# Moving a store, a remainder and edge-block work within one group of a Strassen graph layer

### What does this kernel compute?

```python
agg = jax.ops.segment_sum(x[src], dst, num_segments=50000)
h = jax.nn.relu((x + agg) @ W1 + b1)
y = x + jax.nn.relu(h @ W2 + b2)
out = (y - mean(y)) / sqrt(var(y) + 1e-5)     # over the 512 values of a row
```

### What does the change do?

The store of a group moves from the end of ACT's body of the next group to the body after that, right behind `seed_y` (and once behind the loop for the group before the last). The remainder of B22 goes behind those of T1 and T2 on DVE, and M3 gets a wait for it. On POOL the further gathers of side 1 move behind `last_remainders`. On DVE, only the base window and the first further window of side 0 stay ahead of the sums for C12 and C22; the rest of them come behind.

```diff
-LO11, LO21, LO22, LO_T1, LO_T2 = range(1, 6)
+LO11, LO21, LO_T1, LO_T2, LO22 = range(1, 6)
 # POOL
-            def gather_more(g, n):
-                for s in range(UNITS):
-                    first_further(pool, s, g, n, gather)
+            def gather_more(s, g, n):
+                first_further(pool, s, g, n, gather)
...
                 gather_base(g + 1)
                 last_sums(g)
-                gather_more(g + 1, n)
+                gather_more(0, g + 1, n)
                 last_remainders(g)
+                gather_more(1, g + 1, n)
 # ACT
             def body(g, shape, then, after, first_group=False):
                 seed_y(g)
+                if not isinstance(g, int) or g > 1:
+                    store(g - 2, FULL)
                 if then:
                     seed_hT(0, g + 1)
...
                 if not first_group:
                     normalise(g - 1, FULL, (2, 3))
-                    store(g - 1, FULL)
...
             for_groups(act, body)
+            store(groups - 2, FULL)
             normalise(groups - 1, LAST, range(TILES))
             store(groups - 1, LAST)
 # DVE
                 nc.vector.tensor_tensor(t2, ps_hT[1][:, :], t1, ALU.subtract).then_inc(diff_ready, 1)
-                nc.vector.tensor_tensor(op_lo[:, B22], ps_hT[1][:, :], op_hi[:, B22].bitcast(F32),
-                                        ALU.subtract).then_inc(op_lo_ready, 1)
                 wait_alone(dve, diff_ready, 2 * g + 2)
                 for b, t, hi in ((T1, t1, HI_T1), (T2, t2, HI_T2)):
                     dve.wait_ge(op_hi_ready, 7 * g + hi)
                     nc.vector.tensor_tensor(op_lo[:, b], t, op_hi[:, b].bitcast(F32),
                                             ALU.subtract).then_inc(op_lo_ready, 1)
+                nc.vector.tensor_tensor(op_lo[:, B22], ps_hT[1][:, :], op_hi[:, B22].bitcast(F32),
+                                        ALU.subtract).then_inc(op_lo_ready, 1)
...
                 hidden(g, C11)
                 if then:
-                    first_windows(0, g + 1, n)
+                    place(0, g + 1)(sides[0].base, g + 1)
+                    with dve.If(n[0] > 0):
+                        place(0, g + 1)(sides[0].more[0], uses_so_far(dve, 0, 0, g + 1), 1)
                 sum_c12(g)
                 sum_c22(g)
+                if then:
+                    first_further(dve, 0, g + 1, n, place(0, g + 1), 1)
 # PE
                 pe.wait_ge(z_seeded, g + 1)
+                pe.wait_ge(op_lo_ready, 5 * g + LO22)
                 strassen(g, M3, Z, False)
```

More of the change, by code:

```diff
@@ L515, in _ @@
             n = further_windows(pool, 0)
-            gather_more(0, n)
+            for s in range(UNITS):
+                gather_more(s, 0, n)
             gather_rest(0, n)
@@ L521, in _ @@
             last_sums(0)
-            gather_more(1, n)
+            gather_more(0, 1, n)
             last_remainders(0)
+            gather_more(1, 1, n)
             round_(1, factors=False)
```

### Where does the old version spend its time?

The page is one execution under the profiler, slowest core; times in us unless marked ns, Lnnn a source line. Parts: engine busy times, 40 slices in busy tenths (PEclk is TensorE's granted clock), DMA queues, the critical chain, the costliest instruction groups (busy, mean ns, idle before and its releaser), DMA issues.

```text
span 2535.2 us, 64815 instructions
## 1 busy us (share of the span) xinstructions
PE 2390.6 (94%) x15279; PEld 2138.2 (84%) x15280; DVE 2045.6 (81%) x3645; ACT 1784.7 (70%) x3333; POOL 1107.9 (44%) x1386
## 2 busy tenths in 40 slices
PE   4788999999999999999999999999999999999997
PEld 3787888888888888888888888888888888888886
DVE  5678888888888888887888888888888888888886
ACT  3456677767777777777777777777777777777775
POOL 5344544545444444444444434434434434434433
PEclk7899999999999999999999999999999999999999
DMA  5444454545545444444444444444444444444442
GB/s 148 120 125 149 155 177 139 175 149 166 165 145 174 140 166 149 150 164 149 152 162 150 153 161 151 153 160 151 155 157 157 149 157 159 147 157 163 144 157 101
DMA packets 200957, 386.87 MB, mean 153 GB/s; under 512 B 56232, under 2 KB 56232, under 8 KB 200896
## 3 DMA queue, kind: packets, MB, share of 16 engines
q1 hardware_dynamic: 125856, 207.98, 24.5%
q10 hardware_dynamic: 52096, 103.45, 10.9%
q0 software_dynamic: 22960, 74.96, 10.3%
HBM read 284.23 MB, written 102.83 MB: 153 GB/s over the span
## 4 chain that ended last, share of the span: by engine, by line
PE 61%; DVE 11%; issue 10%; ACT 10%; ACTq 4%; DVEq 2%; DMA 1%; SPq 0%; POOLq 0%; POOL 0%
PE ps_g L1009 29%; PE ps_c L1009 24%; PE ps_hT L1009 8%; ACT rows L638 6%; DVE raw L861 3%; DVE raw L858 3%; ACT ps_c L594 2%; DVE rows L902 2%; ACTq L646 2%; DVE ps_c L887 1%; DVEq L278 1%; DVE ps_c L893 1%; ACT ps_c L612 1%; ACTq L287 1%; ACT hid_hi L611 1%
## 5 line engine op out<-in xcount | busy, mean ns | idle before, releaser
L1009 PE MATMUL ps_c<-op_hi,w_hi 128*128 128x256 f32 x2744 | 787.6, 287 | 78.0 <-ACT ps_c L594 31.1
L1009 PE MATMUL ps_c<-op_lo,w_hi 128*128 128x256 f32 x2744 | 765.2, 279 | 0.0
L1009 PE MATMUL ps_c<-op_hi,w_lo 128*128 128x256 f32 x2744 | 764.3, 279 | 0.0
L1009 PEld LDWEIGHTS ps_c<-op_hi,w_hi 128*128 128x128 f32 x2744 | 517.7, 189 | 135.1 <-ACT ps_c L594 49.4
L1009 PE MATMUL ps_g<-w_hi,hid_hi 128*128 128x512 f32 x1564 | 614.0, 393 | 1.5 <-DVE hid_lo L872 1.5
L1009 PE MATMUL ps_g<-w_hi,hid_lo 128*128 128x512 f32 x1564 | 615.1, 393 | 0.0
L1009 PE MATMUL ps_g<-w_lo,hid_hi 128*128 128x512 f32 x1564 | 611.9, 391 | 0.0
L1009 PEld LDWEIGHTS ps_c<-op_lo,w_hi 128*128 128x128 f32 x2744 | 519.1, 189 | 11.1
L1009 PEld LDWEIGHTS ps_c<-op_hi,w_lo 128*128 128x128 f32 x2744 | 519.3, 189 | 0.0
L623 ACT ACTIVATE hid_hi<-ps_c 128x512 fp32r<-128x512 f32 x294 | 165.6, 596 | 360.3 <-PE ps_g L1009 293.3
L872 DVE SCALAR_TENSOR_TENSOR hid_lo<-ps_c,hid_hi 128x512 fp32r<-128x512 f32 x392 | 254.7, 684 | 184.7 <-ACT ps_c L612 167.1
(11 more groups left out here) (102 smaller groups left out, 3634.6 us busy)
## 6 DMA issues: line engine op xcount, KB each, us to landing
xT_in<-in_xT SPq DMA_DIRECT2D x196, 512.0 KB, 5.0
rows<-in_x SPq DMA_DIRECT2D x97, 1024.0 KB, 5.4
out<-rows ACTq DMA_DIRECT2D x97, 1024.0 KB, 4.3
side_base_rec<-by_dst SPq DMA_DIRECT2D x196, 1.0 KB, 2.8
side_base_gath<-in_x,side_base_rec POOLq DMA_INDIRECT x196, 3.8
side_more_rec<-by_dst SPq DMA_DIRECT2D x91, 1.0 KB, 1.7
side_more_gath<-in_x,side_more_rec POOLq DMA_INDIRECT x91, 4.2
rows<-in_W SPq DMA_DIRECT2D x1, 1024.0 KB, 6.2
```

Of the source, the lines that this page charges most:

```text
L1009: return nc.tensor.matmul(out_, a, b, start=start, stop=stop, skip_group_check=True)
```

### How fast was the old version?

| | |
|---|---|
| median of 3 runs | 2538.92 us (2538.27 to 2540.92) |
| the profiled execution | 2537.0 us, of which its span 2535.2 us |
| busy share of the span | PE 94%, PEld 84%, DVE 81%, ACT 70%, POOL 44% |
| mean granted clock of TensorE | 0.986 |
| DMA | 153 GB/s over the span |
| load of a group's x rows (L353), issue to landing | 5.4 us, median |
| a normalising (L638), mean | 0.81 us |
| the gather of a window on POOL (L450), mean | 1.09 us |

### Did it help?

Faster: a run takes 2.9% less time than it did.

The changed kernel takes 2467.02 us (median of 4 runs, 2464.34 to 2467.57) against 2539.92 before in the same measurement (2538.27 to 2541.92): a ratio of 0.9711, 95% interval 0.9694 to 0.9727, so it is faster by 72.9 us, where 105 were forecast. The time lies in the predicted range, near the 2463 of rival (a). The profiled execution took 2467.57 us with a span of 2465.8; against the span of 2535.2 before, 69.4 us went.

What follows compares the result with a forecast made beforehand. TensorE was taken as the bound, busy 97% of a plain group, with only its small idle to gain. 76 (plain groups) + 9 (two windows) + 20 (first six) = 105 us off 2537.0, so 2433 predicted, range 2416 to 2473.

Steps and rivals of the forecast that it cites:

- rival (a): POOL's first sum gets in ahead of T1's remainder on DVE, M5 stays late; 0.65 us a group, 2463; chance 0.17.
- The store: On ACT, moved behind y: M2's wait for y (0.55 us late a group) goes, M3 loses none to 0.05.
- Rival (b): The store holds ACT past y's end, z comes 0.3 late, M3 stops instead of M2; 2453 us; chance 0.11.
- rival (d): TensorE meets another wait at once, period stays near 23.7; only early groups gain, about 2525 us; chance 0.05.
- SP's load of x rows: On SP, behind the later store: queue moves back some 1.3 us, 5.2 of 6.5 to spare are left, no cost.
- B22 last: On DVE, B22's remainder behind T1's and T2's: T1's is done at 1221.1, M5's 0.385 us wait goes.
- the 0.06: Lead in us of T1's remainder on DVE (1220.41) over POOL's first sum (1220.47), on which M5's gain hangs.
- Rival (c): POOL is first and runs its two sums without a gap; 0.64 us more a group, 2552 us; chance 0.05.
- The new wait for B22's remainder: Second copy onto ps_hT waits for B22's remainder, comes at about 1223.9; over 3.5 us before M3.
- The first six groups: M4's wait for C22 falls by 2.5 to 3 of 2.9 us: 16 us, plus 4 from the clock, together 20.
- a sign of being wrong: M5 still starts 0.4 us late, or idle shows up again ahead of M3, M4 or the second edge block.
- The groups with two windows: M2's load wait of 0.36 us, 0.43 with the slow start, goes in 20 groups: 9 us; M4's wait stays.

Runs made afterwards that it cites:

- the race won: Changed kernel with DVE's wait for T1's high part ahead of that for T2's value: 2424.50 us; or with POOL's first sum waiting for T1's remainder: 2424.62 us.
- the kernels that end both: Changed kernel plus either DVE's wait for T1's high part put earlier (2424.50 us) or a POOL wait for T1's remainder (2424.62 us).

### Why was the prediction right or wrong?

**The store: right.** M2 was given 0.65 us a group without M5's share (rival (a)); 0.60 was measured, with the store alone too. y starts within 0.1 of the end of normalising, the loop's branch is hidden, the store's issue runs beside y's second half, and M3 shows no idle. Rival (b), the stop at M3, and rival (d), a new wait that takes all, are out. SP's load of x rows is issued at 1629.34 in the group above and first read at 1640.63, 11.3 us later, where about 10.6 were forecast: no one waited.

**B22 last: wrong, and here the sum failed.** The step that failed was "On DVE such a step costs 0.13 (...), so 1220.41; POOL's first sum comes 0.19 behind the same event, at 1220.47. DVE is first by 0.06". The 0.13 was read from T2's value behind T1's, where the wait for the other semaphore stands ahead of the wait for the result. At T1's remainder it stands behind it, and that one sequencer instruction makes 0.22 of 0.13. With 0.19 on POOL's side the sign turned. So M5's 0.385 and its slow start of 0.11 stayed: 1.10 a plain group became 0.60, 69 x 0.5 = 35 us of the 105, which is the distance of 32 to the measured 73. That one order decides was right, and rival (a) had the mechanism, the place and, at 2463, nearly the time; its chance was put at 0.17, with the 0.06 counted against it. That the time still lies in the predicted range comes of this: the range was drawn to take in (a). The Trainium skill's rule that issue order decides (SBUF — State Buffer, section "Who interferes with whom") agrees with the groups shown here in which POOL was idle before: 0.03 us behind costs a remainder of 1.82, 0.06 ahead costs POOL a sum of 1.79.

**Rival (c)**, POOL's two sums without a gap, did not come: T1's remainder takes 1.82 and gets in between L491 and L492, as before the change.

**The new wait for B22's remainder** was put at no cost on the copies onto ps_hT. It costs ACT 0.71 there, since B22's remainder ends at 1626.60 behind two blocked ones. In the plain groups it is hidden all the same: in the group above the z copy ends at 1629.69, and M3's first weight load comes at 1629.88, behind no wait.

**The first six groups: the total right by luck.** 20 us were forecast for the start and these groups, 16 from waits and 4 (0 to 8) from the clock, and 22 measured. But while the granted clock rose from 0.93 to 0.99, TensorE's busy time in that stretch fell from 181.91 to 170.80, and the rest of the stretch from 26.9 to 16.05. So the waits gave some 11 us, too few, and the faster matmuls 9 or 10 (nine matmuls fewer are in the stretch, 1 to 2 us), more than the bound of 8. M4's wait did fall from 2.90 to 0.58, but idle came up at the edge blocks, which the prediction had named as a sign of being wrong. Before and after, from 85 us to the end of the six groups:

```profile
L1009 PEld LDWEIGHTS ps_hT<-side_more_onehot,side_more_hi 128*128 128x128 f32 x116 | 18.3, 217 | 3.4 <-issue 2.9
```
```profile
L1017 PEld LDWEIGHTS ps_hT<-side_more_onehot,side_more_hi 128*128 128x128 f32 x116 | 15.6, 189 | 10.3 <-issue 10.0
```

That POOL's order is most of what the edge-block part gives was shown.

**The groups with two windows: mis-sized.** 0.43 was forecast and 0.28 measured ((419.6 - 415.1) / 16): the wait of M2 went, but M4's load, which waited 0.71 in such a group before, waits 0.77 (second row):

```profile
561.71 0.19 PEld L1009 LDWEIGHTS ps_c<-op_hi,w_hi 128*128 128x128 f32 x1 [0.71 <-DVE ps_c L893]
```
```profile
563.06 0.19 PEld L1017 LDWEIGHTS ps_c<-op_hi,w_hi 128*128 128x128 f32 x1 [0.77 <-DVE ps_c L897]
```

What is missing is taken by B22's move. With B22's remainder back, M4's load in such a group waits 0.61, and the same 16 groups take 412.95 us, which is 0.42 less each than before:

```profile
274.05:687.00 412.95, 403.63 (x2626) 360.22 (x2625) 348.59 (x640) 301.19 (x562) 205.00 (x241) 1.00 0.49 163
```

With the move and the race won they take 413.05. So B22's new place costs these groups 0.13 each, and only while POOL comes first; how the delay reaches the C22 sum was not followed step by step.

**Two slips in the prediction's sums** change nothing: 2432 + 1.9 is 2434, not 2433, and rival (d), with the early groups' 20 us alone, comes to 2517, not 2525.

### What carries over to other kernels?

When two engines start from the same event and one of them locks the other out, the order in the program says little: count the sequencer steps between the event and each start, put waits that are fulfilled earlier ahead of the one that matters, or better, write the order out with a wait, which costs nothing where the loser has time. A latency is read from a step with the same waits in the same order, and a lead of a few hundredths of a us is to be treated as an open question, with the other outcome priced. A wait taken off one product shows whether the next one has its own: here two waits in a row each held 0.5 us, and only the kernels that end both reach the 22.5 us of TensorE's own work (2424.5 us, 42.5 under the changed kernel).

### What did the runs show of the hardware that was not expected?

The same code has another lead inside the loop than ahead of it. In the groups that are written out, DVE is first in the changed kernel too: T2's value ends at 117.68, the remainder starts 0.15 behind, 0.03 ahead of POOL, and the sum is the one that takes 1.80.

```profile
116.99 0.69 DVE L865 TENSOR_TENSOR raw<-ps_hT,raw 128x512 f32<-128x512 f32 x1
117.83 2.39 DVE L869 TENSOR_TENSOR op_lo<-raw,op_hi 128x512 fp32r<-128x512 f32 x2
```
```profile
117.86 1.80 POOL L491 TENSOR_TENSOR raw<-raw 128x512 f32<-128x512 f32 x1 [8.93 <-DVE raw L865]
```

There the waits compare with constants, in the loop with values that depend on the loop's register; that the register is the reason was not tried apart from the wait's place. And where POOL runs one operation behind another, the start in its record does not tell when it takes the port: before, DVE's 3.05 us step began at 231.10, 0.49 ahead of the remainder that kept it waiting. Only behind an idle POOL did the recorded starts tell who was first.
